# All four batch tiles of a three-layer interaction kernel written out, in place of an engine loop

**Profiler page.** The page is one execution under the profiler, slowest core; times in us unless marked ns, Lnnn a source line. Parts: engine busy times, 40 slices in busy tenths (PEclk is TensorE's granted clock), DMA queues, the critical chain, the costliest instruction groups (busy, mean ns, idle before and its releaser), DMA issues.

```text
span 720.9 us, 16917 instructions
## 1 busy us (share of the span) xinstructions
PE 681.6 (95%) x3101; PEld 485.2 (67%) x3101; DVE 564.1 (78%) x1520; ACT 455.5 (63%) x1444; POOL 490.4 (68%) x428
## 2 busy tenths in 40 slices
PE   0888999999989999999989999999999999999998
PEld 0455767666766777667777777667787777777763
DVE  3566999899748989999748998799948998989800
ACT  1346667777546876777546776677637776768802
POOL 6768688868747788868737788767748555556600
PEclk9899999999999999999999999999999999999999
DMA  8512030302103030202103021211202020210000
GB/s 281 184 53 60 5 99 8 97 11 81 27 14 94 6 99 10 86 21 72 36 7 101 7 85 23 76 31 45 64 3 87 19 77 25 70 33 1 2 1 0
DMA packets 34940, 37.87 MB, mean 53 GB/s; under 512 B 18109, under 2 KB 21181, under 8 KB 34566
## 3 DMA queue, kind: packets, MB, share of 16 engines
q1 hardware_dynamic: 29702, 35.32, 15.4%
q0 software_dynamic: 5120, 1.32, 1.7%
HBM read 9.49 MB, written 0.00 MB: 13 GB/s over the span
## 4 chain that ended last, share of the span: by engine, by line
PE 74%; issue 10%; POOL 5%; DVE 5%; ACT 2%; DVEq 2%; DMA 1%; POOLq 0%; ACTq 0%
PE ps L805 49%; PE ps L771 12%; PE ps L786 5%; DVE acc L682 4%; PE ps L780 4%; POOL acc L392 3%; PE ps L871 2%; POOL emb L373 1%; POOL emb_first L367 1%; DMA emb_first<-in_tables,rows_first 1%; DVEq L269 1%; PE ps L895 1%; ACT tmp_z L514 1%; DVE x2t L651 1%; PE ps L740 1%
## 5 line engine op out<-in xcount | busy, mean ns | idle before, releaser
L392 POOL TENSOR_TENSOR acc<-acc,tmp_z 128x512 f32<-128x512 f32 x256 | 331.0, 1293 | 155.5 <-ACT tmp_z L514 141.8
L514 ACT ACTIVATE tmp_z<-ps,x0t 128x128 f32<-128x128 f32 x1024 | 292.6, 370 | 142.2 <-PE ps L805 123.6
L682 DVE SCALAR_TENSOR_TENSOR acc<-ps,x0t,acc 128x128 f32<-128x128 f32 x1152 | 327.1, 343 | 53.4 <-PE ps L805 40.4
L805 PE MATMUL ps<-k1h,x1h 128*128 128x512 f32 x640 | 309.1, 483 | 9.8 <-DVE acc L682 5.5
L805 PE MATMUL ps<-k1l,x1h 128*128 128x512 f32 x640 | 254.0, 397 | 0.0
L805 PE MATMUL ps<-k1h,x1l 128*128 128x512 f32 x640 | 253.5, 396 | 0.0
L805 PEld LDWEIGHTS ps<-k1h,x1h 128*128 128x128 f32 x640 | 120.8, 189 | 71.7 <-DVE acc L682 32.7
L373 POOL DMA_INDIRECT emb<-in_tables,rows_now x140 | 133.8, 956 | 32.2 <-issue 12.2
L805 PEld LDWEIGHTS ps<-k1l,x1h 128*128 128x128 f32 x640 | 121.4, 190 | 42.3 <-issue 19.2
L805 PEld LDWEIGHTS ps<-k1h,x1l 128*128 128x128 f32 x640 | 121.1, 189 | 29.6
L771 PE MATMUL ps<-p,k0w 120*128 120x512 f32 x224 | 118.1, 609 | 0.9 <-DVE p L624 0.9
(11 more groups left out here) (62 smaller groups left out, 187.7 us busy)
## 6 DMA issues: line engine op xcount, KB each, us to landing
v<-u SPq DMA_DIRECT2D x315, 80.0 KB
k1raw<-in_k SPq DMA_DIRECT2D x1, 2560.0 KB, 13.2
k2w<-in_k SPq DMA_DIRECT2D x1, 2560.0 KB
emb<-in_tables,rows_now POOLq DMA_INDIRECT x140
diag<-x0t SPq DMA_DIRECT2D x128, 10.0 KB
w<-in_W_top SPq DMA_DIRECT2D x1, 768.0 KB
consts<-in_consts SPq DMA_DIRECT2D x1, 564.0 KB, 4.7
w<-in_W_top SPq DMA_DIRECT2D x1, 512.0 KB
```

What stands on the lines that cost most here:

```text
L392: nc.gpsimd.tensor_tensor(acc[:, n % 2, ACC:, :], acc[:, n % 2, ACC:, :], tmp_z[:, (adds(k) - 1) % TMP_RING, :, :], ALU.add).then_inc(s_ad ...
L514: last_ = nc.scalar.activation(out[:, r, :], ps[:, k % BLK_BANKS, r * H:(r + 1) * H], ACT.Copy, scale=x0t[:, q % 2, n, m:m + 1])
L682: nc.vector.scalar_tensor_tensor(out=out, in0=src, scalar=factor, in1=out, op0=ALU.mult, op1=ALU.add).then_inc(s_y4, 1)
L805: mm = nc.tensor.matmul(ps[:, k % BLK_BANKS, :], x_[:, q % 2, cols], w_[:, R * b:R * (b + 1), :].rearrange("p m o -> p (m o)"), start=(i = ...
```

**Timings so far.**

| | before |
|---|---|
| time, median of 3 runs (lowest to highest) | 719.6 us (719.37 to 720.44) |
| the profiled execution's own time | 722.76 us |
| its span | 720.9 us |
| TensorE matmul busy | 681.6 us (95%) |
| TensorE weight load busy | 485.2 us (67%) |
| VectorE busy | 564.1 us (78%) |
| ScalarE busy | 455.5 us (63%) |
| GpSimd busy | 490.4 us (68%) |
| mean granted TensorE clock | 0.988 |
| instruction queues, moved | 0.70 MB and 0.52 MB |
| chain that ended last, in part | PE 74%, issue 10%, POOL 5%, DVE 5% |

**Computes.**

```python
# e: [512, 40, 16] from 40 tables; k0: [128, 40, 40]; k1, k2: [128, 128, 40]
x, outputs = e, []
for k in (k0, k1, k2):
    x = jnp.einsum('bhd,bmd,ohm->bod', x, e, k)
    outputs.append(jnp.sum(x, axis=-1))
z = jnp.concatenate(outputs, axis=1)
h = jnp.concatenate([z, dense_ctx], axis=1)          # [512, 400]
h = jnp.maximum(h @ W_top1 + b_top1, 0.0)
h = jnp.maximum(h @ W_top2 + b_top2, 0.0)
y = h @ W_top3
```

**Patch.** The loop over the tiles is unrolled in Python on SyncE, GpSimd, ScalarE, VectorE and TensorE. The tile number is then an integer, every wait value a constant, and every slice with a register offset a fixed slice. The helper that put an increment behind a wait, and the semaphore that it counted, are gone; plain waits stand in its places. The work of the engines, its order and the values waited for are the same.

```diff
-        passed = sem("passed")
-
-        def wait_alone(eng, s, value):
-            eng.wait_ge(s, value)
-            eng.sem_inc(passed, 1)
...
-        def tile_loop(eng, body):
-
-            with eng.Fori(0, TILES - 1) as t:
-                body(t, False)
-            body(TILES - 1, True)
+        def all_tiles(body):
+
+            for t in range(TILES):
+                body(t, t == TILES - 1)
...
-                        wait_alone(pool, s_z4, t * NZ + (BASE + count("Z", k)))
-                        wait_alone(pool, s_add, t * NADD + (BASE + adds(k) - 1))
+                        pool.wait_ge(s_z4, t * NZ + (BASE + count("Z", k)))
+                        pool.wait_ge(s_add, t * NADD + (BASE + adds(k) - 1))
...
-            tile(0, False, True)
-            with pool.Fori(1, TILES - 1) as t:
-                tile(t, False)
-            tile(TILES - 1, True)
+            all_tiles(tile)
...
-            tile_loop(act, tile)
+            all_tiles(tile)
...
-                        wait_alone(dve, s_blk, t * TSLOTS + (BASE + k + 1))
+                        dve.wait_ge(s_blk, t * TSLOTS + (BASE + k + 1))
...
-                                wait_alone(dve, s_y4, t * (R * NY) + (done + r - ACC + 1))
+                                dve.wait_ge(s_y4, t * (R * NY) + (done + r - ACC + 1))
...
-            tile_loop(dve, tile)
+            all_tiles(tile)
...
-            tile_loop(pe, tile)
+            all_tiles(tile)
```

More of the change, by code:

```diff
@@ L320, in shift @@
             def shift(c, q, value):
-                wait_alone(sp, s_took, value)
+                sp.wait_ge(s_took, value)
                 for i in range(K1B):
-                    wait_alone(sp, s_p1, c * K1B + (BASE + i + 1 - V_RING))
+                    sp.wait_ge(s_p1, c * K1B + (BASE + i + 1 - V_RING))
                     slot = (K1B * q + i) % V_RING
@@ L331, in spread @@
             def spread(slot, picked):
-                wait_alone(sp, s_took, picked)
+                sp.wait_ge(s_took, picked)
                 for b in range(GB):
@@ L338, in load_ids @@
             def load_ids(rows, value):
-                wait_alone(sp, s_rows, value)
+                sp.wait_ge(s_rows, value)
                 sp.dma_start(ids_now[:, :], t_["ids"][rows, :]).then_inc(s_ids, 16)
@@ L350, in tile @@
                         h = 2 + q // 2
-                        load_ids(bass.ds(t * (HT * P) + h * P, P), lot(t, h))
+                        load_ids(slice(t * (HT * P) + h * P, t * (HT * P) + (h + 1) * P), lot(t, h))
             sp.wait_ge(s_zero, 5)
@@ L355, in _ @@
             load_ids(slice(P, 2 * P), lot(0, 1))
-            tile_loop(sp, tile)
+            all_tiles(tile)
             sp.wait_ge(s_y, 1)
@@ L377, in ahead, with tile @@
             def ahead(t, h):
-                wait_alone(pool, s_ids, t * (HT * 16) + (h + 1) * 16)
-                wait_alone(pool, s_rest, lot(t, h - 1))
+                pool.wait_ge(s_ids, t * (HT * 16) + (h + 1) * 16)
+                pool.wait_ge(s_rest, lot(t, h - 1))
                 nc.gpsimd.tensor_tensor(rows_now[:, :], ids_now[:, :], base[:, :], ALU.add).then_inc(s_rows, 1)
-                wait_alone(pool, s_rows, lot(t, h))
-            def tile(t, last, first=False):
+                pool.wait_ge(s_rows, lot(t, h))
+            def tile(t, last):
                 for k in range(TSLOTS):
@@ L396, in tile @@
                     near = k % HALF_SLOTS
-                    if first and k < HALF_SLOTS:
+                    if t == 0 and k < HALF_SLOTS:
                         for j, at in enumerate(FIRST_AT):
@@ L459, in split0 @@
                 if h == 1:
-                    wait_alone(act, s_pads, 2)
-                wait_alone(act, s_gather, t * (M * 16) + h * (HK * 16))
+                    act.wait_ge(s_pads, 2)
+                act.wait_ge(s_gather, t * (M * 16) + h * (HK * 16))
                 nc.scalar.copy(parts[:, :, :, 0:QK], emb_dm).then_inc(s_part0, 1)
             def split1(t, h):
-                wait_alone(act, s_rest, lot(t, h))
+                act.wait_ge(s_rest, lot(t, h))
                 nc.scalar.copy(parts[:, :, :, QK:2 * QK], rest[:, :, :, :]).then_inc(s_part1, 1)
@@ L474, in took_u1 @@
             def took_u1(c, bank, value):
-                wait_alone(act, s_p1, c * K1B + BASE)
+                act.wait_ge(s_p1, c * K1B + BASE)
                 act.wait_ge(s_misc, value)
@@ L480, in took_pick @@
             def took_pick(slot, spread_value, value):
-                wait_alone(act, s_diag[slot], spread_value)
+                act.wait_ge(s_diag[slot], spread_value)
                 act.wait_ge(s_misc, value)
@@ L491, in lead_x1 @@
             def lead_x1(c, slot):
-                wait_alone(act, s_blk, (c - 1) * SLOTS + BASE)
+                act.wait_ge(s_blk, (c - 1) * SLOTS + BASE)
                 act.wait_ge(s_mm1, (c + 1) * K1B + BASE)
@@ L502, in tile @@
                     if share(k) == "Z":
-                        wait_alone(act, s_blk, t * TSLOTS + (BASE + k + 1))
+                        act.wait_ge(s_blk, t * TSLOTS + (BASE + k + 1))
                         if first_of(k):
-                            wait_alone(act, s_x2t, t * TG + (BASE + g))
+                            act.wait_ge(s_x2t, t * TG + (BASE + g))
                             out = acc[:, g % 2, ACC:, :]
                         else:
-                            wait_alone(act, s_add, t * NADD + (BASE + adds(k) - TMP_RING))
+                            act.wait_ge(s_add, t * NADD + (BASE + adds(k) - TMP_RING))
                             out = tmp_z[:, (adds(k) - 1) % TMP_RING, :, :]
@@ L523, in tile @@
                         act.wait_ge(s_l3, t + (BASE + 1))
-                        nc.scalar.copy(z3[:, bass.ds(t * P, P)], ps[:, L3_BANK, 0:P]).then_inc(s_z3, 1)
-                        nc.scalar.copy(z2[:, bass.ds(t * P, P)], gsb[:, M, 0:P]).then_inc(s_z2, 1)
+                        nc.scalar.copy(z3[:, slice(t * P, (t + 1) * P)], ps[:, L3_BANK, 0:P]).then_inc(s_z3, 1)
+                        nc.scalar.copy(z2[:, slice(t * P, (t + 1) * P)], gsb[:, M, 0:P]).then_inc(s_z2, 1)
                     if s == AT_X1 and not (last and q == CHUNKS - 1):
@@ L539, in tile @@
                         if what == "G":
-                            wait_alone(act, s_z2, t + (BASE + (g == TG - 1 and not last)))
-                            wait_alone(act, s_misc, value)
+                            act.wait_ge(s_z2, t + (BASE + (g == TG - 1 and not last)))
+                            act.wait_ge(s_misc, value)
                             place = g + 1 if last else (g + 1) % TG
@@ L614, in split_rest @@
             def split_rest(t, h):
-                wait_alone(dve, s_part0, lot(t, h))
+                dve.wait_ge(s_part0, lot(t, h))
                 nc.vector.tensor_tensor(rest[:, :, :, :], emb_dm, parts[:, :, :, 0:QK], ALU.subtract).then_inc(s_rest, 1)
             def split2(t, h):
-                wait_alone(dve, s_part1, lot(t, h))
+                dve.wait_ge(s_part1, lot(t, h))
                 nc.vector.tensor_tensor(parts[:, :, :, 2 * QK:3 * QK], rest[:, :, :, :],
@@ L628, in pairs @@
                 c, at = t * CHUNKS + q, K1B * q + i
-                wait_alone(dve, s_v[at % V_RING],
+                dve.wait_ge(s_v[at % V_RING],
                            t * (CHUNKS * K1B // V_RING * S_IN * 16) + (at // V_RING + 1) * (S_IN * 16))
-                wait_alone(dve, s_mm1, c * K1B + (BASE + i + 1 - P1_RING))
+                dve.wait_ge(s_mm1, c * K1B + (BASE + i + 1 - P1_RING))
                 if i == 0:
-                    wait_alone(dve, s_took, u1_value)
+                    dve.wait_ge(s_took, u1_value)
                 multiply(at, ps[0:KP, U1_BANK, :], v[:, at % V_RING, :])
             def rest_x1(c, slot, cols):
-                wait_alone(dve, s_x1h, c + (BASE + 1))
+                dve.wait_ge(s_x1h, c + (BASE + 1))
                 nc.vector.tensor_tensor(x1l[:, slot, :], ps[:, ACC1, :], x1h[:, slot, :].bitcast(F32),
@@ L647, in final @@
                 k = g * BLOCKS - 1
-                wait_alone(dve, s_y4, t * (R * NY) + (BASE + R * count("Y", k)))
-                wait_alone(dve, s_add, t * NADD + (BASE + adds(k)))
-                wait_alone(dve, s_misc, contracted)
+                dve.wait_ge(s_y4, t * (R * NY) + (BASE + R * count("Y", k)))
+                dve.wait_ge(s_add, t * NADD + (BASE + adds(k)))
+                dve.wait_ge(s_misc, contracted)
                 nc.vector.tensor_reduce(x2t[:, slot, :], acc[:, slot, :, :].rearrange("p r h -> p h r"),
@@ L666, in tile @@
                     if share(k) == "Y":
-                        wait_alone(dve, s_blk, t * TSLOTS + (BASE + k + 1))
+                        dve.wait_ge(s_blk, t * TSLOTS + (BASE + k + 1))
                         done = BASE + R * (count("Y", k) - 1)
                         if first_of(k):
-                            wait_alone(dve, s_x2t, t * TG + (BASE + g))
```

(8 more changed lines are left out.)

**Outcome.** New time over old: 0.9735, so faster.

The kernel with all tiles written out took 700.43 us (median of four runs, 699.73 to 701.1) against 719.49 us before on the same chip: 19.1 us less, a ratio of 0.9735 with a 95% interval of 0.9719 to 0.9752. The profiled execution has a span of 698.5 us against 720.9, 22.4 us less. It is more than the medians give, because the profiled execution of before was itself 3.3 us above its median (722.76 against 719.49).

The account below looks back on a forecast made before the run. TensorE was taken to set the pace, so only its time without work or at a lowered clock could be won. Branches 4.2 + looped tiles' inside 3.9 + clock 1.5 = 9.6 us; 719.6 - 9.6 is about 710 us, range 702 to 716.

Parts of the forecast that it names:

- TensorE sets the pace: Written-out tile keeps TensorE busy 99.79 of 100 us, a looped one 99.26; only its lack of work or lowered clock is winnable.
- Two backward branches: At the loop's jumps back between tiles, VectorE idles and TensorE waits for banks; 2.1 us each, 4.2 us for two.
- The inside of the looped tiles: In three looped tiles, VectorE's wait arithmetic and lone waits; 1.6% fewer TensorE instructions started, 7.7 us, half taken, 3.9 us.
- The clock: Third tile's stretch was granted 0.97, about 3 us in 100; half taken, 1.5 us, link to the branch stall not shown.
- Straight code might stall on its fetches: Three more tiles of code, seven VectorE stalls of 2.1 us, 14.7 us, ending about 725 us; held unlikely, slower 0.05.

**Why the prediction was wrong.**

The main cause of the measured 19.1 us is VectorE's instruction stream. Beside its arithmetic VectorE had 1,986 lone wait-and-increment instructions of 21 ns and, in the looped tiles, 1,395 register operations of 40 ns for wait values, and it had almost no slack: in a 37.54 us chunk it waited 1.2 us for TensorE and 2.2 us on itself. Its lateness reached TensorE as banks freed late: TensorE's weight loads waited 32.7 us for VectorE's accumulating operation, which reads the banks, before and 20.0 us after. With VectorE alone written out and freed of the increments the kernel took 709.1 us, 11.8 us less than before on that chip (720.87 us); with every engine but VectorE so treated it took 719.46 us, which is no measurable difference. The rest came only with VectorE and the other engines treated together.

The prediction said 710 us, with a range of 702 to 716; the time was 700.43 us.

- *TensorE sets the pace, and only what leaves it without work can be won.* This held in kind: the first matmul of a bank took 483 ns in both profiles, and waits went away. But the share of busy time on which it rested (99.26 and 99.79 of 100 us) doesn't show the loss: in that same chunk TensorE was idle for 0.27 us, and 0.90 us came back. And the prediction didn't ask how near to its limit VectorE was.
- *Two backward branches, 4.2 us.* This held, in mechanism and about in size. The two chunks with a stall lost 3.1 and 3.9 us. Less 0.7 us, what the first chunk of tile 0 lost without a stall, this leaves 2.4 and 3.2 us; the second also holds a stretch at a lower granted clock, and if the 0.8 us between them is put down to it, the two stalls make 4.8 us. The 0.17 us that the prediction set beside the stall is a wait for ScalarE before the matmul that makes the field copies, not a wait of the matmul that had stalled; VectorE's first multiply after it waited 0.20 us, so the comparison stands all the same. VectorE's branch suffices for a stall: with VectorE the only engine that loops, TensorE still waited 1.96 us. TensorE's own branch took longer on its sequencer, but its matmuls followed one another until 209.0 us, about when the branch begun at 205.5 us was done. With VectorE straight and the others looping, the start of tile 1 still lost 38.91 - 37.45 = 1.5 us, and TensorE waited 0.97 us there for ScalarE.
- *The inside of the looped tiles, 7.7 us by the windows, of which half, 3.9 us, was taken.* This is the step that failed. It priced the inside by what a looped tile took beyond the written-out one. Measured from chunk to chunk of equal work, and without branch stalls and clock, the three looped tiles lost 4.39 + 4.08 + 4.06 = 12.5 us (the slowed chunk of the third tile counted as its like in the second). Two things went wrong. Counting instructions in windows of equal time compared different mixes of work, and the halving made a number that was already too small smaller. And the straight tile was taken for the end state, when it still carried the lone waits: it and the tail won another 2.3 us, to which the prediction gave nothing. With all tiles written out but the increments kept, the kernel took 710.27 us, 10.6 us less than before on that chip; without them it took 700.43 us, about as much again. The forecast of 9.6 us had the loop in its sum and left the increments out. That 710.27 us is so near to the predicted 710 us is in part luck, as 1.5 us of the sum was for the clock.
- *The clock, 1.5 us.* Not shown to be part of the change. In the profiled execution of before, the third tile had two stretches at a lower granted clock that after lacks. An estimate of their cost, from what their chunks lost beyond the like chunks of tile 1, is (3.91 - 3.14) + (2.75 - 1.31) = 2.2 us in that one trace. Both followed an idle time of TensorE in which it waited for VectorE, of 2.09 and of 1.46 us; but one of 1.70 us in the same trace was followed by no fall. Nor does the gain need the clock: on the chip where parts of the change were run the kernel before had four runs at a mean granted clock of 0.998, above the 0.993 to 0.995 of after, and they took 718.26 to 719.35 us.
- *Straight code might stall on its fetches.* It didn't. The straight kernel moved 0.72 MB of instructions against 1.22 MB, and no tile start of it shows a stall like that of the branch: the first chunks of tiles 1, 2 and 3 took 37.45, 37.46 and 37.44 us.

TensorE's sequencer shows branches of 3.28 and 3.63 us in the kernel before, and one of 0.08 us, which fits the last, the one that falls through. Here the rows of the loop's branch in the kernel before (count, min/median/max ns, first to last start):

```profile
L286 PEldq COMPARE_BRANCH  x3: 82/3278/3632, 205.5 to 537.1; - x3
...
L286 DVEq COMPARE_BRANCH  x3: 55/63/63, 209.5 to 541.0; - x3
```

On VectorE the branch itself reads 63 ns, and the stall shows only as 3.45 us of idle time before the first operation behind it. What the Trainium skill says of branches agrees with these rows: the page Runtime: NRT & Kernel Launch, section Instruction fetch mechanics, has instructions fetched ahead in sequence, so that a branch taken to code outside what is loaded waits for a fetch, while straight code hides its fetches. That the stall here is a fetch was not shown by a run. The Trainium skill's page Advanced Engine Details and Errata, section Control Flow Timing, puts a compare-and-branch at about 108 ns; the branches taken on TensorE took some thirty times that, so for a jump over a long body the measurement decides.

Open: with VectorE alone treated, 709.1 - 700.43 = 8.7 us were still to come from the other engines (the two kernels ran in separate comparisons), though those engines treated without VectorE gave nothing that can be measured. In that run's trace about 2.8 us of it lie at the two tile starts (ScalarE idled 1.73 us there), 2.1 us in one chunk at a lower clock, and most of the rest in small pieces inside the looped tiles. Which of the other engines makes those pieces was not tried.

**What to carry to other kernels.**

An engine at 78% busy can be the one that holds back an engine at 95%: register operations and lone waits aren't in its busy time, so look at how long it waits for the engine it feeds on, and how long on itself. Compare equal work, from one marked instruction to the same one a stage later, and not instruction counts in equal times. And before a stage stands as the model of the end state, check that it is free of everything that the change takes away.

**What the runs showed that was not expected.**

- Taken together, lone waits of 21 ns on VectorE's sequencer cost no less than 40 ns operations of arithmetic in front of waits that the computing instructions carry: the loop with 1,395 register operations and 118 lone waits on VectorE took 707.86 us (707.4 to 709.94), straight code with 1,986 lone waits 710.27 us (709.42 to 712.99). The two kernels differ on the other engines too, so the medians alone don't say that VectorE's lone waits are the dearer; that VectorE's own cost something is clean in the straight tile, where a chunk takes 36.85 or 36.86 us with them and 36.64 or 36.65 us without.
- Together the two costs are more than their sum inside a tile: over straight code without increments (36.64 us a chunk) the loop with its register waits cost 0.14 us and the lone waits 0.28 us, both together 0.90 us. In the chunk VectorE still waited 3.3 us for TensorE with the first alone and 3.4 us with the second, but 1.2 us with both: its slack takes up either, not both.
- In the kernel before, TensorE's granted clock fell for some us and came back within tile 2. Of the windows below the second has a mean of 0.65, so part of it ran at the lower of the two levels (1.2 GHz of 2.4), with 13 matmul records in 4 us against 21 in the next. The two rows behind them are the matmuls after TensorE's idle times before this fall and before a second one:

```profile
376.00:380.00 4.00, 1.91 (x8) 1.19 (x6) 2.32 (x8) 2.66 (x9) 1.60 (x3) 0.93 0.10 31
380.00:384.00 4.00, 4.00 (x13) 3.10 (x12) 3.50 (x9) 1.53 (x6) 2.67 (x3) 0.65 0.33 105
384.00:388.00 4.00, 4.00 (x21) 2.75 (x20) 3.74 (x13) 2.88 (x10) 3.23 (x3) 1.00 0.38 114
...
378.44 0.49 PE L805 MATMUL ps<-k1h,x1h 128*128 128x512 f32 x1 [2.09 <-DVE acc L682]
...
459.49 0.81 PE L780 MATMUL ps<-diag,x2t 128*128 128x328 f32 x2 [1.46 <-DVE x2t L651]
```

The second fall lies in the window from 460 to 469 us of the same trace, which has 0.81 with TensorE busy for 8.86 of 9 us. An idle time as long was not always followed by one: with VectorE alone written out 1.60 us was, with all written out but the increments kept 1.58 us at the same place was not. What brings such a fall about stays open.
